# A shorter last edge block and earlier node inputs in a hypergraph convolution kernel

## What was changed

The last block computes and scatters two tiles instead of four. Nine instead of eight x updates come ahead of the rank products, so 16 instead of 17 are left for the end. Their inputs are loaded in four transfers of four into the buffers of the edge inputs as these come free. Two of the 16 updates stand ahead of the last values products, the others behind them; they use PSUM banks 0 and 1 instead of 6 and 7, and ScalarE instead of SP issues their stores. SP's wait for all stores moves from ahead of the first part's load to ahead of the first load of node rows (ScalarE waits for them as well).

```diff
-    x_first, x_sorting = 8, 24
+    x_first, x_sorting = 9, 24
+    x_sorted = x_first + x_sorting
+    last_w = (last_tiles + 1) * P
...
+        x_gap = early[:, sums_w:sums_w + R * KC * BLOCK].rearrange("p (u x n) -> p u x n", u=R, x=4)
...  SP
+                for n in range(x_sorted - 4, x_sorted):
+                    store_x(n)
...
-                for n in range(x_sorted, n_bin):
-                    load_x(n)
-                    store_x(n - 4)
-                for n in range(n_bin - 4, n_bin):
-                    store_x(n)
+                x_g = x_cols.rearrange("(b p) n -> p b n", p=P)
                 for u in range(R):
-                    sp.wait_ge(sent[u], 16 * T * (n_block // R))
+                    sp.wait_ge(e_low, n_block + (u - R + 1))
+                    sp.dma_start(x_gap[:, u, :, :], x_g[:, x_sorted + 4 * u:x_sorted + 4 * u + 4, :])\
+                      .then_inc(xg_here[u], 16)
+                for u in range(R):
+                    sp.wait_ge(sent[u], 16 * (T * (n_block // R) - (T - last_tiles - 1 if u == R - 1 else 0)))
...
-                for u in range(4):
-                    sp.wait_ge(xt_stored[u], 16 * ((n_bin + 3 - u) // 4))
...
                         for n in due(at_, LOAD_X):
+                            if n == 0:
+                                updates_stored()
                             load_nodes(n)
...  GpSimd
+                for u in range(R):
+                    send(n_block // R - 1, u, T if u < R - 1 else last_tiles + 1)
...  ScalarE
+                def gap_update(n):
+                    act.wait_ge(xt_stored[n % 4], 16 * (n // 4))
+                    act.wait_ge(xt_up, n + 1)
+                    act.activation(x_made[:, n % 4, :], ps[:, n % 2, 0:D], ACT.Copy).then_inc(xt_out, 1)
+                    act.wait_ge(xt_out, n + 3)
+                    act.dma_start(xu_b[n], x_made[:, n % 4, :]).then_inc(xt_stored[n % 4], 16)
...
                     row_ends(n_block // R - 1, u)
-                    weights(n_block // R - 1, u)
-                act.wait_ge(va_taken, 2 * n_block + 2)
-                for n in range(x_sorted, n_bin):
-                    take_update(n)
+                    if u == R - 1:
+                        gap_update(x_sorted)
+                        gap_update(x_sorted + 1)
+                    weights(n_block // R - 1, u, T if u < R - 1 else last_tiles + 1)
+                for n in range(x_sorted + 2, n_bin):
+                    gap_update(n)
...
+                        if at_ == 4:
+                            updates_stored()
...  TensorE
-                hidden(1, n_block - 1)
+                hidden(1, n_block - 1, last_w)
                 values(0, n_block - 2)
-                values(1, n_block - 1)
-
-                pe.wait_ge(va_taken, 2 * n_block + 2)
-                for n in range(x_sorted, n_bin):
-                    update_x(n)
-                    if n == x_sorted + 2:
+
+                def gap_update(n):
+                    u, x = divmod(n - x_sorted, 4)
+                    pe.wait_ge(xg_here[u], 16)
+                    pe.wait_ge(xt_out, n + 1)
+                    for k in range(KC):
+                        last = pe.matmul(ps[:, n % 2, 0:D], x_gap[:, u, x, k * P:(k + 1) * P], w_upd[:, KC + k, :],
+                                         start=(k == 0), stop=(k == KC - 1))
+                    last.then_inc(xt_up, 1)
+
+                gap_update(x_sorted)
+                gap_update(x_sorted + 1)
+                values(1, n_block - 1, last_tiles + 1)
+                for n in range(x_sorted + 2, n_bin):
+                    gap_update(n)
+                    if n == x_sorted + 5:
                         peak(1)
```

More of the change, by code:

```diff
@@ L90, in gnn_kernel @@
     digit = 1024
-    x_first, x_sorting = 8, 24
+    x_first, x_sorting = 9, 24
+    x_sorted = x_first + x_sorting
+    last_w = (last_tiles + 1) * P
+    assert last_tiles == 1 and n_bin - x_sorted == 4 * R
     assert 2 * x_sorting <= n_bin <= 64 and n_row < digit * digit
@@ L283, in gnn_kernel @@
         fill_set, fill_made, filled = sem("fill_set"), sem("fill_made"), sem("filled")
-        xt_here = sems("xt_here", 4)
+        xt_here, xg_here = sems("xt_here", 4), sems("xg_here", R)
         xt_up, xt_out, xt_stored = sem("xt_up"), sem("xt_out"), sems("xt_stored", 4)
@@ L375, in store_x @@
                     sp.dma_start(xu_b[n], x_made[:, n % 4, :]).then_inc(xt_stored[n % 4], 16)
-                x_sorted = x_first + x_sorting
                 for n in range(4):
@@ L455, in load_nodes, with updates_stored @@
                     sp.dma_start(xu[n % 2][:, 0:b1 - b0, :], xu_by_bin[:, b0:b1, :]).then_inc(xu_here[n % 2], 16)
-                for u in range(4):
-                    sp.wait_ge(xt_stored[u], 16 * ((n_bin + 3 - u) // 4))
+                def updates_stored():
+                    for u in range(4):
+                        sp.wait_ge(xt_stored[u], 16 * ((n_bin + 3 - u) // 4))
                 with sp.If(far > 0):
+                    updates_stored()
                     sp.wait_ge(steps_made, 1)
@@ L507, in _, with send @@
                 pool.reg_mov(bound, n_row - 1)
-                def send(t, u):
+                def send(t, u, tiles=T):
                     pool.wait_ge(row_meta, R * t + (u + 1))
@@ L513, in send @@
                     pool.reg_add(bound, limit, 1)
-                    for j in range(T):
+                    for j in range(tiles):
                         pool.indirect_dma_start(
@@ L523, in _ @@
                 pool.wait_ge(filled, 16 * (n_bin // 2 * 2 + 4))
-                with pool.Fori(FILLED_AT // R, n_block // R) as t:
+                with pool.Fori(FILLED_AT // R, n_block // R - 1) as t:
                     for u in range(R):
                         send(t, u)
+                for u in range(R):
+                    send(n_block // R - 1, u, T if u < R - 1 else last_tiles + 1)
             @block.scalar
@@ L562, in edges_high, with hidden_high @@
                     act.activation(e_t[0][:, u % 2, :, :], e_in[:, u, :, :], ACT.Copy).then_inc(e_high, 1)
-                def hidden_high(n, u):
+                def hidden_high(n, u, w=BLOCK):
                     act.wait_ge(va_up, n + 1)
                     for k in range(KC):
-                        to = ps[:, 2 * (u % 2) + k, :]
+                        to = ps[:, 2 * (u % 2) + k, 0:w]
                         act.wait_ge(x_up, KC * n + (2 * KC + k + 1))
-                        act.activation(x_t[0][:, u % 2, k, :], to, ACT.Relu, bias=cols[:, 0, k:k + 1])\
+                        act.activation(x_t[0][:, u % 2, k, 0:w], to, ACT.Relu, bias=cols[:, 0, k:k + 1])\
                            .then_inc(x_high, 1)
@@ L581, in row_ends, with weights @@
                        .then_inc(row_meta, 1)
-                def weights(t, u):
+                def weights(t, u, tiles=T):
                     act.wait_ge(clamped, R * t + (u + 1))
-                    act.activation(row[:, u, :, D:VA], kept[:, :, :], ACT.Exp, bias=minus_base[:, 0:1])\
+                    act.activation(row[:, u, 0:tiles, D:VA], kept[:, 0:tiles, :], ACT.Exp, bias=minus_base[:, 0:1])\
                        .then_inc(w_here, 1)
@@ L594, in _, with updates_stored @@
                 act.wait_ge(tables, 1)
+                xu_b = x_upd.rearrange("(b p) d -> b p d", p=P)
+                def gap_update(n):
[4 more added lines that the diff above has]
+                    act.dma_start(xu_b[n], x_made[:, n % 4, :]).then_inc(xt_stored[n % 4], 16)
+                def updates_stored():
+                    for u in range(4):
+                        act.wait_ge(xt_stored[u], 16 * ((n_bin + 3 - u) // 4))
                 def made_ahead(t):
@@ L607, in _ @@
                     if u < R - 1:
-                        hidden_high(n_block - R + u + 1, u + 1)
+                        hidden_high(n_block - R + u + 1, u + 1, BLOCK if u < R - 2 else last_w)
                     if u < 1:
@@ L784, in _, with hidden @@
                 PARTS = [(0, 0), (0, 1), (1, 0)]
-                def hidden(u, n):
+                def hidden(u, n, w=BLOCK):
                     pe.wait_ge(e_low, n + 1)
@@ L792, in hidden, with values @@
                             for a, b in PARTS:
-                                last = pe.matmul(ps[:, 2 * u + m, :], w_in[b][:, k, m * P:(m + 1) * P],
-                                                 e_t[a][:, u, k, :], start=(k == 0 and a + b == 0),
+                                last = pe.matmul(ps[:, 2 * u + m, 0:w], w_in[b][:, k, m * P:(m + 1) * P],
+                                                 e_t[a][:, u, k, 0:w], start=(k == 0 and a + b == 0),
                                                  stop=(k == KC - 1 and a == 1))
                         last.then_inc(x_up, 1)
-                def values(u, n):
+                def values(u, n, tiles=T):
                     pe.wait_ge(x_low, KC * n + 3 * KC)
-                    for j in range(T):
+                    for j in range(tiles):
```

(31 more changed lines are left out.)

## The program it belongs to

```python
x = relu(hyper_node @ W_v2e + b_v2e)              # 100000 x 256, one row per edge
alpha = sum((x @ W_K + b_K) * att_r, axis=-1)     # 8 heads
ex = exp(leaky_relu(alpha, 0.2) - amax[seg])
w = ex / maximum(segment_sum(ex, seg)[seg], 1e-16)
out = segment_sum((x @ W_V + b_V) * w, seg) + att_r          # 6250 x 256
out = layernorm(out); out = relu(layernorm(out + relu(out @ W_rff + b_rff)))
out = relu(concat([out, hyperedge]) @ W_upd + b_upd)
return layernorm(hyperedge + out)
```

## Baseline

| | us |
|---|---|
| time, median of 3 runs | 1790.91 (1790.49 to 1792.9) |
| the profiled execution, its own time | 1791.81 |
| its span in the trace | 1789.9 |
| TensorE busy (share of the span) | 1732.3 (97%) |
| VectorE busy | 1424.2 (80%) |
| ScalarE busy | 1013.3 (57%) |
| GpSimd busy | 881.8 (49%) |
| mean granted TensorE clock, share of full speed | 0.984 |

### Profiler output for the unedited kernel

One profiled execution on the slowest core, in us unless ns is written; L12 is line 12 of the kernel. 1 busy time (PEld: TensorE's weight loads), 2 busy tenths in 40 slices (PEclk: granted clock), 3 DMA queues, 4 the chain that ended last, 5 costly groups with the idle time before them and its releaser, 6 DMA issues.

```text
span 1789.9 us, 32051 instructions
## 1 busy us (share of the span) xinstructions
PE 1732.3 (97%) x10054; PEld 1461.9 (82%) x10055; DVE 1424.2 (80%) x2864; ACT 1013.3 (57%) x1981; POOL 881.8 (49%) x800
## 2 busy tenths in 40 slices
PE   7999999999999999999999999998799999999985
PEld 5578888888888888888888888887678788878863
DVE  8978778787878787877778777874588999988982
ACT  1256666666666666666666666664344555454452
POOL 0037777777777777777777777775000000000000
PEclk9999999999999999999999999999899999999996
DMA  4446777777777775655555555553898888887831
GB/s 130 165 142 233 234 234 227 229 235 233 222 233 234 228 244 189 192 187 182 190 191 185 183 192 191 182 198 133 339 332 300 313 296 299 299 302 279 299 121 47
DMA packets 129684, 395.77 MB, mean 221 GB/s; under 512 B 21334, under 2 KB 54864, under 8 KB 129632
## 3 DMA queue, kind: packets, MB, share of 16 engines
q1 hardware_dynamic: 84959, 278.93, 48.1%
q0 software_dynamic: 37632, 109.25, 16.1%
q10 hardware_dynamic: 7040, 6.93, 1.1%
HBM read 247.95 MB, written 147.46 MB: 221 GB/s over the span
## 4 chain that ended last, share of the span: by engine, by line
PE 92%; DVE 4%; issue 1%; ACT 1%; DMA 1%; SPq 0%; ACTq 0%; DVEq 0%
PE ps L805 33%; PE ps L793 31%; PE ps L882 10%; PE ps L905 6%; PE ps L879 3%; PE ps L880 3%; PE ps L906 2%; PE ps L731 2%; PE ps L896 1%; PE ps L739 1%; PE ps L749 1%; PE ps L750 1%; PE ps L871 1%; DVE lows L1268 1%; DVE late L1131 1%
## 5 line engine op out<-in xcount | busy, mean ns | idle before, releaser
L515 POOL DMA_INDIRECT binned_rows<-late,at x784 | 877.9, 1120 | 361.3 <-issue 194.4
L805 PEld LDWEIGHTS ps<-w_va,lows 128*128 128x128 f32 x4704 | 586.8, 189 | 45.6 <-DVE late L1176 41.1
L805 PE MATMUL ps<-w_va,lows 128*128 128x264 f32 x4704 | 613.2, 286 | 2.0 <-DVE late L1176 2.0
L793 PE MATMUL ps<-lows,w_in 128*128 128x512 f32 x2352 | 580.5, 394 | 1.2 <-issue 1.2
L793 PEld LDWEIGHTS ps<-lows,w_in 128*128 128x128 f32 x2352 | 427.2, 187 | 91.6 <-issue 1.4
L1122 DVE TENSOR_TENSOR lows<-ps,lows 128x512 fp32r<-128x512 f32 x392 | 269.4, 687 | 91.3 <-ACT ps L572 89.5
L1176 DVE TENSOR_TENSOR late<-ps,late 128x512 f32<-128x512 f32 x392 | 252.5, 687 | 70.6 <-ACT late L585 70.6
L1116 DVE TENSOR_TENSOR lows<-early,lows 128x1024 fp32r<-128x1024 f32 x196 | 240.1, 1225 | 55.1 <-ACT lows L562 54.8
L585 ACT ACTIVATE late<-kept,minus_base 128x32 f32<-128x32 f32 x196 | 63.5, 324 | 386.1 <-DVE kept L1165 386.1
L570 ACT ACTIVATE lows<-ps,cols 128x512 fp32r<-128x512 f32 x392 | 267.2, 682 | 9.6 <-PE ps L793 4.2
L572 ACT ACTIVATE ps<-ps,cols 128x512 f32<-128x512 f32 x392 | 257.0, 656 | 0.0
(11 more groups left out here) (147 smaller groups left out, 1286.3 us busy)
## 6 DMA issues: line engine op xcount, KB each, us to landing
early<-binned_rows SPq DMA_DIRECT2D x147, 819.0 KB, 6.6
early<-in_edge_attr SPq DMA_DIRECT2D x196, 512.0 KB, 4.0
binned_rows<-late SPq DMA_DIRECT2D x49, 477.8 KB
binned_rows<-late,at POOLq DMA_INDIRECT x784
late<-in_x_cols SPq DMA_DIRECT2D x49, 128.0 KB, 2.5
x_update<-late SPq DMA_DIRECT2D x49, 128.0 KB, 2.5
late<-in_x SPq DMA_DIRECT2D x11, 512.0 KB, 8.2
late<-x_update SPq DMA_DIRECT2D x11, 512.0 KB, 9.1
```

The costliest lines, as they stand in the source:

```text
L515: pool.indirect_dma_start(rows, bass.IndirectOffsetOnAxis(ap=at[:, u, j:j + 1], axis=0), row[:, u, j, :], None, bounds_check=bound, oob_is ...
L793: last = pe.matmul(ps[:, 2 * u + m, :], w_in[b][:, k, m * P:(m + 1) * P], e_t[a][:, u, k, :], start=(k == 0 and a + b == 0), stop=(k == KC ...
L805: last = pe.matmul(ps[:, 4 + j, 0:VA], x_t[a][:, u, k, j * P:(j + 1) * P], w_va[b][:, k, :], start=(k == 0 and a + b == 0), stop=(k == KC ...
```

## Expected

Bound: the chain hanging on the x updates, not throughput. Sums 12.5 us earlier and loads 17 earlier bracket the gain, taken as 15.4, with the added store issues and the start at nothing: 1775.5 us, range 1771.5 to 1782.

## Measured

New time over old: 0.9922, so faster.

| | before | after |
|---|---|---|
| time, median of 4 runs each, us | 1791.91 (1790.49 to 1793.78) | 1778.36 (1777.52 to 1780.11) |
| ratio to before, 95% interval | 1 | 0.9922 (0.9907 to 0.9937) |
| the profiled execution, its own time | 1791.81 | 1780.11 |
| its span in the trace | 1789.9 | 1778.3 |
| TensorE busy (share of the span) | 1732.3 (97%) | 1726.5 (97%) |

A forecast was written before the change was run, and what follows sets the result against it.

The forecast's parts named there:

- The main cause of the gain: Between last edge block and sums: a chain of 17 x updates, about 0.86 us each, fed through SP's ring of four.
- Loads near 1243.5, updates done near 1245.5: After the last block: SP waits only for scatters, loads 17 us earlier; fourteen updates from about 1233 take 12 us.
- The way to a slower kernel that was named: Updates on ACT each wait 2.5 us for a store: 14 take 35 us, sums start near 1272; slower, chance 0.03.
- its 1797 us: Whole kernel's forecast time, about 1797 us, if each update on ACT comes to wait for a store.
- One update hides among the rank products at the start: Start of the kernel, TensorE: one x update moved there is hidden among the rank products.
- From the last copy to the sums the same 4.5 us as before, so that they begin near 1250: TensorE after the last update's copy: 4.5 us to the sums' first instruction, near 1250, 12.5 us earlier.
- The gain lies between TensorE's start (12.5 us earlier) and the loads' (17), taken as 15.4: Whole kernel: gain between 12.5 and 17 us, as a full ring also removes part of 4.7 idle us; 15.4 taken.
- An earlier start of the sums is kept one for one once TensorE is full: Sums from 1340 us: TensorE is busy 59 of 60 us, so an earlier start is kept one for one.

## Looking back

### Why the prediction was right in its direction and too high in its gain

The forecast was 1775.5 us (1771.5 to 1782), 15.4 us less than the 1790.91 known of the kernel before; measured were 1778.36 us, 13.55 less than the 1791.91 measured beside it. The main cause of the gain is the one that was named: before, 17 updates of x stood between the last values products and the sums and waited for inputs that SP loaded through a ring of four. From the end of those products to the last copy they took 22.4 us; in the changed kernel 14 updates, their inputs already there, take 12.9. With the last block left whole this rearrangement of the updates alone made the kernel 9.5 us faster; the short block alone made it 4.5 us faster. SP's later wait for the stores adds nothing that these runs can tell: put back ahead of the loads, it left a gain of 13.3 us. How the 9.5 us split between the inputs loaded ahead, the two updates placed in TensorE's wait and the one moved to the start was not run.

- *Loads near 1243.5, updates done near 1245.5.* Right: 1243.81 and 1245.82. The issues of the stores on ScalarE cost the updates nothing in the changed kernel: they still follow each other with 0.48 us of idle time and 0.38 of copy. The way to a slower kernel that was named, each copy waiting for a store, did not arise there; its 1797 us was not the sum of its own terms either, as sums that start 9.5 us later, kept one for one, give 1800.
- *One update hides among the rank products at the start.* Wrong by little: it runs ahead of them, and TensorE's first product of the edge blocks moves from 96.36 to 96.98 us.
- *From the last copy to the sums the same 4.5 us as before, so that they begin near 1250.* This is the step that failed. That time is TensorE's wait at a branch, and it grew to 8.3 us: the sums began at 1254.12. Without the branch on TensorE (and the value read for it) its first instruction came 0.05 us after the last copy; with the part loads held until the updates were stored the wait was 4.9 us; with the last block whole, and loads again beside the branch, 7.6. The wait is thus the branch's, and it is long when the part loads fill the DMA: during the wait its engines were 1.00 busy in the changed kernel, 0.49 with the loads held, 0.37 before. That what it waits for is code is likely but not seen outright, as the profile names no releaser. The nearest evidence is that a packet of an instruction queue came 2.0 us after the last copy before, 1.9 with the loads held, 5.2 in the changed kernel and 5.0 with the last block whole, and TensorE's first instruction 2.5 to 3.1 us behind it each time. The Trainium skill's "Runtime: NRT & Kernel Launch" (Instruction fetch mechanics) says that a taken branch to code outside the loaded window must first fetch it by DMA; the runs agree, with 0.05 us without the branch against 8.3 with it, though none shows where the loaded window ended.
- *The gain lies between TensorE's start (12.5 us earlier) and the loads' (17), taken as 15.4.* Right in form, too high in size: the profiled pair gained 11.6, between the 8.4 us of TensorE's start and the 16.8 of the loads'. The 15.4 was chosen within its bounds and not worked out. Of the 16.8, 2.0 were lost as the second part took 9.9 us instead of 7.9 to land, and 2.5 as TensorE came late from the branch: its products start 6.03 us after the landing, while before, without the branch and with the loads held it is 3.5. The slow landing has stores of the updates beside it; it was 8.9 us without the branch, with the stores there as well, and 8.0 with the loads held until after them, so that the stores are likely a part of it and not all. That leaves 12.3 at the second part's products (1272.03 to 1259.70). About 0.9 more go before the stage is full; a longer stretch at the low clock is a likely part of it, as the granted clock was 0.66 from 1254.1 to 1264.0, against 0.81 from 1266.3 to 1276.0 before.
- *An earlier start of the sums is kept one for one once TensorE is full.* Right: 11.4 us apart at the parts from 1310 us of the kernel before on and at the last node batch, 11.6 at the end.

That the time fell inside the range, with one of its terms nearly twice the forecast, owes something to how wide the range was: the 3.8 us that the wait grew by cost the kernel about 2.5. The executions scatter by 2 to 3 us, so that the 13.55 us of the medians and the 11.7 of the profiled pair are the same result; the account above is that of the pair.

### What to carry to other kernels

Where a stage ends in a branch, the first instruction after it can come microseconds late, and later the more the DMA carries beside it: 4.5 us became 8.3 here. So a wait called "issue" with no releaser, right behind a branch, is not a constant to be taken over into the sum after a change that moves transfers next to it. An earlier transfer is worth only what it does not take back elsewhere: loads that started 4.1 us earlier left the span as it was, as the second part landed only 2.2 us earlier and TensorE came 3.6 us later from its branch. A chain of small steps that waits for inputs through a short ring is worth clearing by loading the inputs ahead into buffers that have come free.

### What the runs showed of the hardware

- With a branch on TensorE 4.5 us passed from the last copy to its first instruction in a light stretch of the DMA (0.37 busy) and 8.3 beside large loads (1.00 busy); without the branch it was 0.05. "DMA: Bandwidth & Descriptors" of the Trainium skill (Queues, rings and completion order) says that each DMA engine takes turns between its queues by packets; a longer wait beside full queues agrees with it, as far as the wait is a fetch.
- TensorE stood idle through that wait and came back at the 1.2 GHz level of its two: the granted clock was 0.50 from 1254.1 to 1260.0. The first 12 products took 5.65 us, in the kernel before, after the shorter wait, 4.70, and the next 12 of the changed kernel 2.83 us. Its windows show the low clock beside full speed afterwards (the clock stands ahead of the last two numbers):

```profile
1254.10:1260.00 5.90, 5.88 (x14) 4.49 (x14) 3.19 (x3) 2.63 (x2) 0.00 (x0) 0.50 0.84 344
1254.10:1264.00 9.90, 9.88 (x35) 8.12 (x36) 6.74 (x6) 4.16 (x3) 0.00 (x0) 0.66 0.79 304
1264.00:1287.00 23.00, 23.00 (x128) 19.56 (x127) 17.97 (x15) 7.73 (x8) 0.00 (x0) 1.00 0.96 354
```
